# Row attention, window attention and MLP on one core: small vector work spread over strips, the first window strip's preparation started a row strip sooner, and warming products added

### What does this kernel compute?

```python
# x: 256 rows (4 x 64) of 64 positions, 64 channels
q, k, v = x @ wq + bq, x @ wk + bk, x @ wv + bv          # attention along each row
x = gamma * (softmax(q @ k.T) @ v) + x
shortcut = x
xw = windows_8x8(layernorm(x) * n1w + n1b)               # 64 tokens a window
a, v = scores_8_heads(xw @ qkv_w.T + qkv_b)
out = softmax(a + rel_pos_bias) @ v
xf = concat(rfft(xw).real, rfft(xw).imag)                # along the 64 tokens
af, vf = scores_8_heads(xf @ qkv_w.T + qkv_b)
xr = irfft(softmax(af) @ vf)
x = shortcut + (out + xr) @ proj_w.T + proj_b
h = gelu((layernorm(x) * n2w + n2b) @ fc1_w.T + fc1_b)
x = x + h @ fc2_w.T + fc2_b
```

### What does the change do?

- The inverse root of the first layer norm is split in a first guess and three Newton steps. For strips 0 to 3 these stand behind row strips 24 to 26 (before: all behind 24); for strips 4 to 31 behind units 1, 2, 3 of window strip 0 and unit 0 of strip 1 (before: all behind unit 0).
- The statistics of row strips 29 and 30 are taken behind unit 0 of window strip 0, those of 31 behind unit 1 (before: 29 ahead of the first maximum, 30 and 31 behind unit 0).
- The conversion of the bias to f16 parts stands behind row strips 27 to 29 (before: behind the row stage), and the MLP's weight preparation at the program's start (before: ahead of the first maximum).
- Window strip 0's tokens, queries and keys, their lower parts and the spreads by DMA stand a row strip sooner, the keys' matmuls two.
- TensorE gets warming products (a 128x256 bf16 matmul whose result is not used): six behind each of row strips 29 to 31, 32 (before: 30) ahead of the first scores, 16 around strip 1's queries and keys, eight in each unit of window strip 0; 98 instead of 30 in all.
- The MLP statistics of the last three strips come in four pieces behind the MLP's vector steps 0 to 3 (before: all ahead of step 0). GpSimd's zeroing of one part of the keys goes to the program's start.

```diff
--- before.py
+++ after.py
...
-    def newton(engine):
+    def newton(engine, only=None):
         engine.wait_ge(guessed, 2)
-        for n in range(NEWTON):
+        for n in range(NEWTON) if only is None else (only,):
...
+    def first_guess(dve):
+        dve.tensor_scalar(var[:, :, :], mv[:, lo:hi, :, 1], EPS, None, ALU.add).then_inc(step, 1)
+        dve.wait_ge(step, 1)
+        dve.tensor_scalar(guess_bits, var_bits, 1, None, ALU.logical_shift_right).then_inc(step, 1)
+        dve.wait_ge(step, 2)
+        dve.tensor_scalar(guess_bits, guess_bits, -1, ROOT_GUESS, ALU.mult, ALU.add).then_inc(step, 1)
+
+    def newton(dve, n):
+        dve.wait_ge(step, 3 + 3 * n)
+        dve.scalar_tensor_tensor(term[:, :, :], guess[:, :, :], -0.5, guess[:, :, :], ALU.mult, ALU.mult
+                                 ).then_inc(step, 1)
+        dve.wait_ge(step, 4 + 3 * n)
+        dve.tensor_tensor(term[:, :, :], term[:, :, :], var[:, :, :], ALU.mult).then_inc(step, 1)
+        dve.wait_ge(step, 5 + 3 * n)
+        to = guess[:, :, :] if n < NEWTON - 1 else rstd[:, lo:hi, :]
+        dve.scalar_tensor_tensor(to, term[:, :, :], 1.5, guess[:, :, :], ALU.add, ALU.mult).then_inc(step, 1)
...
+    def sync_alongside(sp):
+        def after(i):
+            if i == 29:
+                sp.wait_ge(row.sems["zeroed"], 5)
+                spread_queries_upper(sp, 0, 0)
+            if i == 30:
+                spread_queries_lower(sp, 0, 0)
+        return after
...
     def gpsimd_alongside(pool):
+        pool.memset(k_parts[:, :, 3, :], 0.0).then_inc(fourth_zeroed, 1)
+
         def after(i):
-            if i == 24:
-                pool.memset(k_parts[:, :, 3, :], 0.0).then_inc(fourth_zeroed, 1)
-            if i == 26:
+            if i == 27:
                 early_ready(pool)
                 normalise(pool, 0)
-            if i == 29:
+            if i == 28:
                 tokens_low(pool, 0, 0)
                 normalise(pool, 1)
+            if i == 29:
+                queries_low(pool, 0, 0)
             if i == 30:
-                queries_low(pool, 0, 0)
+                pool.wait_ge(fourth_zeroed, 1)
+                keys_low(pool, 0, 0)
+                pool.wait_ge(k_lower, 1)
+                spread_keys(pool, 0, k_spread_first)
         return after
 
     def gpsimd(pool):
-        pool.wait_ge(fourth_zeroed, 1)
-        keys_low(pool, 0, 0)
-        pool.wait_ge(k_lower, 1)
-        spread_keys(pool, 0, k_spread_first)
         tokens_low(pool, 1, 1)
...
                 transform(0, ps_m0)
-            if i == 30:
+            if i == 29:
                 pe.wait_ge(wqk_split, 3)
                 queries(0, ps_m0)
+                pe.wait_ge(row.sems["qk_ready"], STRIPS * 2)
+                keys(0, ps_k0)
+            if i > 28:
+                pe.wait_ge(row.sems["v_ready"], STRIPS)
+                keep_warm(pe, bank[:, 2, 256:512], ident16, 6)
 
         def ahead():
-            pe.wait_ge(row.sems["qk_ready"], STRIPS * 2)
-            keys(0, ps_k0)
             pe.wait_ge(prepared, 3)
             pe.wait_ge(row.sems["v_ready"], STRIPS)
             pe.matmul(ps_pb, bvt[0:C, :], K["proj_w"][0:C, 0:C], start=True, stop=True).then_inc(pb_made, 1)
             last.offset(pe)
             pe.wait_ge(row.sems["x1_ready"], STRIPS * 4)
             transform(1)
-            keep_warm(pe, ps_warm, ident16, 6)
+            keep_warm(pe, ps_warm, ident16, 4)
             values(0, 0, ps_k0)
             const_scores(0, ps_m0)
-            keep_warm(pe, ps_warm, ident16, 24)
+            keep_warm(pe, ps_warm, ident16, 16)
             pe.wait_ge(bias_split, 6)
             wait(pe, v_ready, 2)
             wait(pe, cs_ready, 1)
             pe.wait_ge(pb_set, 1)
+            keep_warm(pe, ps_warm, ident16, 12)
             scores(0, 0, 0)
             wait(pe, tokens_ready, 6)
             queries(1)
+            keep_warm(pe, ps_pt[0][:, 0:256], ident16, 8)
             keys(1)
+            keep_warm(pe, ps_pt[0][:, 0:256], ident16, 8)
 
         def body(s, par):
             for u in range(UNITS):
@@ -1073,6 +1100,9 @@
                     queries(s + 2, ps_q)
                 if u == 3 and exists(s, -1):
                     inverse(s - 1, 1 - par)
+                if isinstance(s, int) and s == 0:
+                    wait(pe, probs_ready, u * 2)
+                    keep_warm(pe, ps_pt[0][:, 0:256], ident16, 8)
                 turn(s, u)
...
+        last.prepare(dve)
+
+    def last_deviations(dve):
+        def after(i):
+            if i == 0:
+                dve.wait_ge(stats_ready, STRIPS * 4)
+                moments3(dve)
+            if i == 1:
+                guesses3(dve)
+                newton3(dve, 0)
+            if i == 2:
+                newton3(dve, 1)
+            if i == 3:
+                newton3(dve, 2)
+                ready3(dve)
+        return after
 
     def vector_alongside(dve):
+        by_group = lambda v: v.rearrange("p (x g) j -> p g x j", g=4)
+
+        def bias_part(q):
+            dve.wait_ge(bias_split, 2)
+            dve.tensor_copy(bias16[0:64, :, :, q, :], by_group(bias_hi[0:64, :, :])).then_inc(bias_split, 1)
+            dve.tensor_tensor(bias16[64:128, :, :, q, :], by_group(bias_f[64:128, :, :]),
+                              by_group(bias_hi[64:128, :, :]), ALU.subtract).then_inc(bias_split, 1)
+
         def after(i):
             if i == 24:
                 dve.wait_ge(row.sems["mv_ready"], EARLY)
-                early_deviations(dve)
+                early_guess(dve)
+                early_newton(dve, 0)
+            if i == 25:
+                early_newton(dve, 1)
+            if i == 26:
+                early_newton(dve, 2)
+            if i == 27:
+                dve.wait_ge(row.sems["bias_loaded"], 2 * 8 * 16)
+                dve.tensor_copy(bias_hi[:, :, :], bias_f[:, :, :]).then_inc(bias_split, 1)
+            if i == 28:
+                bias_part(0)
+            if i == 29:
+                bias_part(1)
         return after
...
-        dve.wait_ge(row.sems["bias_loaded"], 2 * 8 * 16)
-        dve.tensor_copy(bias_hi[:, :, :], bias_f[:, :, :]).then_inc(bias_split, 1)
-        dve.wait_ge(bias_split, 2)
-        by_group = lambda v: v.rearrange("p (x g) j -> p g x j", g=4)
-        for q in range(2):
-            dve.tensor_copy(bias16[0:64, :, :, q, :], by_group(bias_hi[0:64, :, :])).then_inc(bias_split, 1)
-            dve.tensor_tensor(bias16[64:128, :, :, q, :], by_group(bias_f[64:128, :, :]),
-                              by_group(bias_hi[64:128, :, :]), ALU.subtract).then_inc(bias_split, 1)
         last.prepare_offset(dve)
         dve.wait_ge(pb_made, 1)
         dve.tensor_tensor(pb[:, :], ps_pb, K["proj_b"], ALU.add).then_inc(pb_set, 1)
-        row.last_stats(dve, (STRIPS - 3,))
-        last.prepare(dve)
         maximum(0, 0, 0)
         subtract(0, 0)
 
@@ -1218,9 +1274,17 @@
                     maximum(*after)
                     subtract(after[0], after[2])
                 if isinstance(s, int) and s == 0 and u == 0:
-                    row.last_stats(dve, (STRIPS - 2, STRIPS - 1))
+                    row.last_stats(dve, (STRIPS - 3, STRIPS - 2))
+                if isinstance(s, int) and s == 0 and u == 1:
+                    row.last_stats(dve, (STRIPS - 1,))
                     dve.wait_ge(row.sems["mv_ready"], STRIPS)
-                    rest_deviations(dve)
+                    rest_guess(dve)
+                if isinstance(s, int) and s == 0 and u == 2:
+                    rest_newton(dve, 0)
+                if isinstance(s, int) and s == 0 and u == 3:
+                    rest_newton(dve, 1)
+                if isinstance(s, int) and s == 1 and u == 0:
+                    rest_newton(dve, 2)
                 if u == 2:
...
-        dve.wait_ge(stats_ready, STRIPS * 4)
-        moments3(dve)
-        guesses3(dve)
-        newton3(dve)
-        ready3(dve)
...
         def alongside(i):
-            if i == 29:
+            if i == 28:
                 act.wait_ge(consts_loaded_b, 16)
                 act.wait_ge(prepared, 3)
                 tokens(0, 0, ps_m0)
+            if i == 29:
+                queries(0, ps_m0)
+                query_upper(0, 0)
+            if i == 30:
+                keys(0, ps_k0)
+                key_upper(0, 0)
 
         def ahead():
-            queries(0, ps_m0)
-            query_upper(0, 0)
-            keys(0, ps_k0)
-            key_upper(0, 0)
             tokens(1, 1)
...
-    def each_strip(engine, body, first=-3):
-
-        for i in range(first, 2):
+    def each_strip(engine, body, first=-3, head=2, after=None):
+
+        for i in range(first, head):
             body(i, i % 2)
-        with engine.Fori(0, (STRIPS - 6) // 2) as turn:
+            if after:
+                after(i)
+        with engine.Fori(0, (STRIPS - 4 - head) // 2) as turn:
             for v in range(2):
-                body(turn * 2 + (2 + v), v)
```

(56 more changed lines are left out.)

### What did one profiled run look like?

One profiled execution on the slowest core, in us unless ns is written; L12 is line 12 of the kernel. 1 busy time (PEld: TensorE's weight loads), 2 busy tenths in 40 slices (PEclk: granted clock), 3 DMA queues, 4 the chain that ended last, 5 costly groups with the idle time before them and its releaser, 6 DMA issues.

```text
span 743.4 us, 39992 instructions
## 1 busy us (share of the span) xinstructions
PE 693.5 (93%) x15200; PEld 534.4 (72%) x15200; DVE 586.6 (79%) x1510; ACT 478.8 (64%) x995; POOL 295.5 (40%) x389
## 2 busy tenths in 40 slices
PE   8899998888999999999999999999999999879995
PEld 6567665566788888887888878888888888635542
DVE  3478787767888888888888888888888889867672
ACT  2455553445766777677767777677767774568884
POOL 6355564742342324332342324332433332334443
PEclk9999998769999999999999999999999999989998
DMA  4345453422222222232223222232223222012222
GB/s 99 79 103 122 110 120 71 98 65 52 54 68 67 67 49 59 61 77 49 53 64 74 56 49 64 60 74 49 55 64 76 52 49 53 2 26 50 50 51 52
DMA packets 95332, 48.25 MB, mean 65 GB/s; under 512 B 66376, under 2 KB 94024, under 8 KB 95288
## 3 DMA queue, kind: packets, MB, share of 16 engines
q1 hardware_dynamic: 91352, 43.33, 25.1%
q0 software_dynamic: 3392, 4.18, 2.5%
q10 hardware_dynamic: 544, 0.13, 0.1%
HBM read 9.81 MB, written 8.42 MB: 25 GB/s over the span
## 4 chain that ended last, share of the span: by engine, by line
PE 53%; DVE 16%; SPq 16%; issue 7%; DMA 4%; DVEq 1%; ACT 0%; POOL 0%; POOLq 0%
PE bank L1012 13%; PE bank L1029 11%; SPq L1441 8%; PE bank L999 5%; DVE below_max L1147 4%; DVE nmax L1131 4%; PE bank L989 4%; PE bank L934 3%; SPq L371 3%; PE bank L955 3%; PE bank L907 2%; PE bank L909 2%; PE bank L908 2%; SPq L392 1%; SPq L377 1%
## 5 line engine op out<-in xcount | busy, mean ns | idle before, releaser
L1147 DVE TENSOR_TENSOR below_max<-bank,nmax 128x1024 f32<-128x1024 f32 x128 | 156.7, 1225 | 8.4
L1308 ACT ACTIVATE probs_t<-bank 128x512 f32<-128x512 f32 x256 | 139.0, 594 | 32.1 <-PE bank L1012 31.0
L1012 PE MATMUL bank<-consts_a_sb,below_max 128*128 128x128 f32 x1024 | 138.8, 279 | 2.9 <-DVE below_max L1147 2.2
L1029 PEld LDWEIGHTS bank<-v,probs_t 128*64 128x64 f32 (+1 forms) x6144 | 109.7, 120 | 27.8 <-ACT probs_t L1308 12.8
L1012 PEld LDWEIGHTS bank<-consts_a_sb,below_max 128*128 128x128 f32 x1024 | 115.8, 143 | 13.3 <-issue 4.1
L1029 PE MATMUL bank<-v,probs_t 128*64 128x18 f32 (+1 forms) x6144 | 123.0, 196 | 1.9 <-ACT probs_t L1308 1.9
L1131 DVE TENSOR_REDUCE nmax<-bank 128x16 f32<-128x1024 f32 x64 | 78.1, 1220 | 40.8 <-PE bank L999 40.8
L832 POOL TENSOR_TENSOR q_parts<-q,q_parts 128x512 f16<-128x512 f32 x32 | 37.0, 1158 | 161.9 <-ACT q_parts L1274 161.9
L826 POOL TENSOR_TENSOR tokens_lower<-tokens_c,tokens_upper 128x512 f16<-128x512 f32 x32 | 37.3, 1165 | 129.7 <-ACT tokens_upper L1262 129.5
L1135 DVE TENSOR_REDUCE tile_max<-bank 128x16 f32<-128x1024 f32 x64 | 78.1, 1220 | 5.4 <-PE bank L999 4.6
L999 PEld LDWEIGHTS bank<-k_rows,q_rows 32*64 32x64 f16 x4096 | 42.9, 107 | 29.6 <-issue 27.7
(11 more groups left out here) (168 smaller groups left out, 1384.1 us busy)
## 6 DMA issues: line engine op xcount, KB each, us to landing
k_rows<-k_parts SPq DMA_DIRECT2D x120, 128.0 KB, 2.7
q_rows<-q_parts SPq DMA_DIRECT2D x128, 64.0 KB, 2.1
x_in<-x_rows SPq DMA_DIRECT2D x32, 128.0 KB, 2.3
x_rows<-x SPq DMA_DIRECT2D x32, 128.0 KB, 2.3
q_rows<-q_parts SPq DMA_DIRECT2D x128, 32.0 KB, 1.9
out<-y SPq DMA_DIRECT2D x96, 32.0 KB
xw<-x_rows POOLq DMA_DIRECT2D x62, 32.0 KB, 2.4
xw<-x_rows SPq DMA_DIRECT2D x62, 32.0 KB
```

Source lines behind the costliest of these rows:

```text
L1012: last = pe.transpose(ps_pt[h2][:, n * 128:(n + 1) * 128], below[:, u % 2, h2, n * 128:(n + 1) * 128], K["ident"])
L1029: last = pe.matmul(ps_o[lo:lo + rows, head * NV:(head + 1) * NV], probs_t[:, u % 2, h2, tile * 128 + lo:tile * 128 + lo + rows], vw[:, par ...
L1147: dve.tensor_tensor(below[:, u % 2, :, :].rearrange("p h (n j) -> p (h n) j", j=N), ps_pair(u), nmax[:, u, :, :].rearrange("p h n -> p (h ...
L1308: act.activation(probs_t[:, u % 2, h2, :], ps_pt[h2], ACT.Exp).then_inc(probs_ready, 1)
```

### What were the times without the change?

| What | Value |
|---|---|
| Time, median of 3 runs (range) | 740.43 us (739.15 to 744.2) |
| Profiled execution, its own time | 744.97 us |
| Its span | 743.4 us |
| TensorE busy (matmul) | 693.5 us, 93% |
| VectorE busy | 586.6 us, 79% |
| ScalarE busy | 478.8 us, 64% |
| GpSimd busy | 295.5 us, 40% |
| Mean granted TensorE clock | 0.967 |

### What happened to the run time?

Run time went down by 1.2%.

The changed kernel takes 733.89 us (median of 4 runs, 731.77 to 734.44). The kernel before took 741.8 us beside it. The ratio is 0.988, with a 95% interval of 0.984 to 0.9919: 7.9 us by the medians, 8.9 us by the ratio. The forecast was 732 us.

What follows compares the result with a forecast made beforehand. TensorE was taken to bound the steady middle, so only three seams could change: 740.4 - 4 (MLP start) - 5 (window strip 0) + 1 (hand-over), about 732 us, 8 in 10 between 725 and 739.

Steps and rivals of the forecast that it cites:

- the first term: MLP start: last strips' statistics in pieces behind later steps take TensorE's idle wait off the path, 4 us net saved.
- the third item: MLP start: TensorE should not fall to half clock behind the statistics, worth perhaps 2 us more.
- The second term: Window strip 0: VectorE's 7.4 us block spread over five units hides partly, warmed TensorE nears full clock; 5 us saved.
- The third term: Hand-over from rows to windows: spread starts earlier, but last row strips end some 4 us later; 1 us lost.

### Why the prediction came out right in the time and wrong in two of its three terms

The forecast was 732 us from three terms: 4 us off at the start of the MLP, 5 us off in window strip 0, 1 us lost at the hand-over from rows to windows. Measured were 733.89 us against 741.8, a ratio of 0.988 (0.984 to 0.9919).

**The main cause is the first term, and it held.** VectorE took the statistics of the last three strips in one block while TensorE stood idle for 4.10 us. In pieces behind the first four MLP steps, and nothing else changed, the kernel took 736.7 us against 741.83, a ratio of 0.9929 (0.9897 to 0.9961), 5.1 us; with the block put back into the whole change it took 736.53 us. From the last residual of the window stage to the end it took 90.4 to 91.4 us in all five traces with the pieces and 93.8 to 95.8 us in all four with the block. The forecast had 4 us: 4 of idle time, 2 of clock, some 2 given back. In the trace of the whole change TensorE does not wait at the place of the 4.10 us; in the four steps behind it waits 0.15, 0.60, 0.22 and 1.23 us, and the outputs of these steps come 3.1, 2.7 and 4.0 us apart in place of 2.4, 2.6 us given back. The clock was the third item. Behind the block TensorE ran at 0.50 of full speed and the first two outputs came 3.9 us apart, where the next came 2.4. These are four microseconds of the kernel before (length, busy us of PE, PEld, DVE, ACT, POOL, granted clock, DMA share, GB/s):

```profile
656.00:660.00 4.00, 4.00 (x18) 1.89 (x17) 1.84 (x6) 1.92 (x4) 1.32 (x3) 0.50 0.06 12
```

With the whole change the granted clock was 1.00 from 640 to 664 us, where the MLP starts. Of a kernel whose TensorE waits in every turn the Trainium skill (TensorE: Matmul & The Clock Gate, section on HAM oscillation) says that the wait is paid once as idle time and once more because the work behind it starts at half clock. The trace agrees with that for a single wait: the pieces were worth 5.1 us against a wait of 4.10 us, though they gave 2.6 us back.

**The second term, 5 us in window strip 0, was nothing by the first residual.** The forecast said that VectorE's block of 7.4 us would partly hide and that a warm TensorE would run the strip near full clock. Both happened, and from the first scores to the first residual the kernel took 41.10 us after 40.87 before:

```profile
150.88:191.75 40.87, 37.31 (x776) 28.78 (x780) 31.35 (x61) 24.62 (x45) 15.32 (x18) 0.79 0.22 53
143.16:184.26 41.10, 35.24 (x824) 28.16 (x828) 34.39 (x70) 24.28 (x45) 15.67 (x19) 1.00 0.23 55
```

Other traces say the same: where the code of this stretch was as before it took 40.9, 41.1, 41.2 and once 44.0 us, and with the changed code and the products 40.8, 41.1, 42.0 and 42.0 us. The second strip's first scores came 3.7 us sooner after the first scores than before (19.7 us instead of 23.4), and the next strip gave it back (17.9 us instead of 14.0). The step that failed: the price of half a clock and the work put off were taken as time saved, when another engine stood right behind. That engine was VectorE, whose work was put off into the second strip. From 149.5 to 180.8 us the profile of the whole change shows no wait of VectorE for another engine; from 172 us on, with the clock at 1.00, TensorE was busy for 6.04 of 8 us and VectorE for 7.56. In the stretch from the first scores to the first residual VectorE was busy for 34.39 us where it had been for 31.35: the statistics of row strip 29 were moved into it, and the first guess and the Newton steps took 5.5 us in pieces against 4.0 us in the block.

The clock was worth something behind the first scores, but little at the end of the seam. Without the 68 added warming products the way from the first scores to the first residual took 43.5 us at a mean granted clock of 0.84, 2.4 us more; the first scores, though, came 34.3 us after row strip 24 and not 36.0, so that the whole seam took 77.80 us against 77.06. With only the two VectorE blocks spread the seam took 77.37 us at a clock of 0.85. The Trainium skill (Perfetto Trace Analysis, section on optimizing Scalar and DVE operations) says that where VectorE is not saturated but makes other engines wait, breaking up its instructions may let work be completed sooner. The trace agrees, for a block of instructions broken up: in the MLP VectorE was busy for 58.81 of 95.75 us and the pieces won 5 us; in window strip 0, where it had no wait for another engine, they won nothing.

**The third term, 1 us lost at the hand-over, had the wrong sign.** The forecast held the last row strips back by some 4 us, because TensorE would wait for the tokens' lower part, expected little more than 1 us sooner than before. It was there 7.1 us sooner, and TensorE waited 1.28 us. The first scores came 7.7 us sooner in the traced pair, in which both executions reach row strip 24 at 107.2 us; against the trace with only the MLP's pieces, in which they come 40.0 us after that strip by the same code as before, it is 4.0 us. The forecast also counted the spread of the early Newton steps as even with the bias parts that were moved in, and this failed too: with these steps spread and the hand-over as before, the first scores came 36.2 and 36.4 us after row strip 24 in two traces, where with the block it was 43.7 and 40.0 us; with the whole change it was 36.0 us.

So the sum of 8 us was right by luck: a gain of nothing and a loss that was a gain stood for each other. In the traces the gain forecast inside window strip 0 was made ahead of it.

**The two parts of the seam are not additive.** With the early steps spread alone, the stretch from row strip 24 to the first residual fell from 84.5 (and 84.0 in a second execution of the same code) to 77.5 us. With the earlier hand-over, the warming products and the rest of the change, but the early steps in one block, it fell to 79.6 and 79.8 us. With both it took 77.1 and 77.5 us: behind the spread steps the earlier hand-over added at most 0.5 us. That fits the times: the two VectorE blocks spread alone (ratio 0.9882) did as much as the whole change (0.988), though the rest by itself, with both blocks back in place, took 737.86 us, a ratio of 0.9933.

**What stays open.** In time the spread of the early steps alone is worth 0.26%, with an interval from 0.59% faster to 0.07% slower, that is 4.4 us at most, while its traced seam is 6.5 to 7 us shorter. Both traces with the seam as before are of executions longer than their kernel's median (744.97 against 741.8 us, and 738.49 against 736.7 with the MLP's pieces), so their seams may be long ones. How the 2 to 3 us that the MLP does not account for divide between the early steps and the hand-over is not settled.

### What carries over to other kernels?

In this kernel small vector work that stood in one block at the start of the MLP cost its length and then the half clock behind it. Look in the trace for the wait of TensorE that such a block ends, and spread that block first: here the pieces gave 5.1 of the 7.9 us. Before the clock of TensorE is given a price, read which engine is busy in the same stretch: vector work moved about inside a stretch that VectorE filled changed the order and not the end, and warming products that won 2.4 us there had cost 1.6 us ahead of it. Parts that shorten the same seam are tried singly and together, since only one of them may count. And a stretch is read in more than one trace: the same code took 40.9 us in one execution and 44.0 us in another.

### What did the runs show of the hardware that was not expected?

The same VectorE instruction on 16 columns took 1.64 us in the kernel before and 0.17 us with the MLP pieces alone. In the first case GpSimd was issuing a DMA when the instruction began (109.58 to 110.77 us) and went on to zero a part of the keys. First the kernel before, then the one with the MLP pieces alone, where the zeroing came later:

```profile
110.19 1.64 DVE L276 TENSOR_SCALAR ln_early_guess<-ln_early_guess 128x16 int32<-128x16 int32 x1
110.76 0.98 POOL L842 MEMSET k_parts<- 128x1024 f16 x1
```

```profile
108.65 0.17 DVE L277 TENSOR_SCALAR ln_early_guess<-ln_early_guess 128x16 int32<-128x16 int32 x1
109.76 0.98 POOL L843 MEMSET k_parts<- 128x1024 f16 x1
```

The MLP's pieces show the like beside another GpSimd operation. In the changed kernel four of their instructions took 0.53 to 0.62 us where the others took 0.16 to 0.23; each of the four began while GpSimd made a lower part of the normalised strip, and ended 0.03 to 0.04 us behind it:

```profile
644.88 0.73 POOL L1526 TENSOR_TENSOR xhat_parts<-xhat,xhat_parts 128x256 f16<-128x256 f32 x1 [1.51 <-DVE xhat_parts L1622]
645.11 0.53 DVE L229 TENSOR_SCALAR mean_var<-ln_last_square 128x12 f32<-128x12 f32 x1
```

No run moved GpSimd's work by itself, so that it is the cause was not shown.

In the last window strip, where the code is the same, eight transposes took 1.04 us in some executions and 1.91 us in others. First the changed kernel, then the changed kernel with the early steps in a block:

```profile
635.16 1.91 PE L1033 MATMUL bank<-consts_a_sb,below_max 128*128 128x128 f32 x8
```

```profile
633.94 1.04 PE L1033 MATMUL bank<-consts_a_sb,below_max 128*128 128x128 f32 x8
```

In the changed kernel the granted clock was 0.79 from 632 to 640 us, and between the residuals of strips 29 and 30 the distance to the kernel before shrank from 6.8 to 5.1 us. Over all nine traces this stretch took 13.59 us at a mean granted clock of 1.00 in five and 15.05 to 15.24 us at 0.89 in four, the whole change among them. TensorE idles there between short stretches of work, and whether its clock falls differs from one execution to the next. That is 1.65 of the 2.4 us by which the middle of the changed kernel's trace is longer.
